# Dense parts of the row maxima, layer-norm scalars off VectorE, and a new order on all engines

## The chip, the cores and the metric

One Trainium2 chip. The kernel runs on 8 cores, one program on each, every core with its own share of the batches; the cores do not talk to each other. The metric is device time in microseconds (us) of the slowest core; smaller is better. The engines of a core are PE (TensorE), DVE (VectorE), ACT (ScalarE), POOL (GpSimd) and SP (SyncE, which only issues DMAs); SBUF is the on-chip memory that they share.

## What is computed

```
x  = x + attention(layernorm(x), ctx)        # x, ctx: 64 batches x 64 channels x 256 positions, float32
x  = x + ffn(layernorm(x))

attention:  q = Wq a + bq;  k = Wk c + bk;  v = Wv c + bv      # 8 heads of 8 channels
            q, k = rope(q), rope(k)                            # the first 4 channels of a head are rotated
            out = softmax(q k^T / sqrt(8)) v;   Wo out + bo
layernorm(x) = (x - mean) / sqrt(var + 1e-5)                   # over the last axis
ffn:        silu(mx(x) mx(Wg)^T) * (mx(x) mx(Wu)^T), then mx(inner) mx(Wd)^T
mx(.):      blocks of 32 along the last axis share a power-of-two scale; each element is rounded
            to a tiny float (x and inner: 3 mantissa bits, weights: 1)
```

## The kernel before

A core has 8 batches, worked on as 4 pairs. A pair fills the 128 partitions: 2 batches of 64 channels, 256 positions along the free axis. Steps with a number on the end are instances: `ln1_stats3` is the statistics of pair 3, `max8` the ninth score tile.

For each pair p: DVE takes the statistics of x (`ln1_stats`, `ln1_moments`) and makes minus the mean and var + eps of them, two operations on one column each (`ln1_scales`, L880 and L881). POOL raises the variance to the power −0.5 (`ln1_rstd`) and normalises (`normalise_x`). PE projects q and k in float32 (`project_qk`, L610) and v; ACT evacuates PSUM. The rotation is two multiplications and an addition: `first_rotation` for pair 0 on DVE, `rope` for pairs 1 to 3 on POOL (three stages a pair, so `rope3` to `rope5` belong to pair 2). q and k are then cut into three bf16 parts, high and middle on ACT (`high`, `middle`), the remainders between them on POOL (`rest`, `low`), and six products of the parts are stacked along the contraction axis, in `q_stack` and `k_stack`. The stacks of pair 0 are loaded straight from SBUF, half of the tiles on SP's queue (`stacks` 0 and 1), half on ACT's (`first_tiles`); those of pairs 1 to 3 go through DRAM, `parts_out` and then `stacks` on SP.

Attention works by batch (8 of them), each with 8 score tiles. `scores` (PE, L568) makes the scores of one tile in PSUM; DVE takes minus their row maxima (`max`, L888) into the tile `nm`. When the eight tiles of a batch are done, POOL cuts the 16 columns of maxima into a high, a middle and a low bf16 part, four operations in a chain (`cut_max`, 4 a batch; L1180 casts, L1184 subtracts); PE turns them (`turn_max`, L629), ACT evacuates them (L758), and SP loads them by DMA as three more rows of `q_stack` (`load_max`, L506). `scores_t` (PE, L582) then makes the transposed scores with the maximum already taken off, ACT takes the exponential (`exp`, L740), and `pv` (PE, L594) multiplies with v. The output of a pair is turned, divided by the row sums on DVE, turned back, projected and added to x (`residual`). The second layer norm and the quantised feed-forward follow, pair by pair: `ln2_*`, `x_*`, `gate_up`, `silu`, `inner`, `inter_*`, `down`, `finish`, `store`.

Beside all this the weights are quantised in 6 chunks of 128 x 1024: loaded by SP (`load_weights` i loads chunk i + 1, chunk 0 before the steps), block maxima, powers and their inverses on DVE (`w_amax` L1025, `w_power` L1030, `w_inverse` L1035), scaled on POOL (`w_scaled` L1208), then `w_anchor` (ACT), `w_round` (DVE L1043 and L1046), `w_add` (DVE L405), `w_subtract` (POOL L1217) and `w_quant` (POOL L1222).

The tile `nm` is float32 with five parts a batch (maximum, rest, high, middle, low). The three bf16 parts lie in the upper halves of float32 elements: every access to them is bf16 with a step of two elements. The lower halves are zeroed once by a memset on POOL.

The order on every engine is written out by hand in the table `AT`: for each kind of step a tuple of numbers, one for each instance. The program runs over `STEPS` numbers; at each, every engine issues its instances that are due, in a fixed order of kinds. An engine thus works through its own list in order, and semaphores make it wait for what another engine has to deliver. `AT` sets nothing but the orders: a step that waits holds up everything behind it on its engine or DMA queue. SP's queue is such a list too.

## Time and profile before

| | us |
|---|---|
| median of 3 runs (136.65 to 137.01) | 136.79 |
| the profiled execution, its own time | 137.09 |
| span of its slowest core (core 1), first to last instruction | 135.3 |
| spans of the 8 cores | 132.3 to 135.3 |

| engine, slowest core | busy us | share of the span |
|---|---|---|
| PE, matmuls | 104.1 | 77% |
| PE, weight loads (beside matmuls) | 54.2 | 40% |
| DVE | 109.8 | 81% |
| ACT | 81.3 | 60% |
| POOL | 94.5 | 70% |

A profile is one execution. Busy time counts instructions that run, not those that issue DMAs or wait. In the rows below a line such as L888 is a line of the kernel, `a<-b` is what it writes and reads, sizes are partitions x elements, and the bracket at the end is the idle time of the engine ahead of the instruction and what ended it. SPq and ACTq are the DMA queues of SP and ACT: the time there is that of issuing. The granted clock of TensorE is a share of its full speed, 2.4 GHz.

### The profile page before, as it was taken

The numbers are of one execution on the slowest core, as the hardware profiler recorded it, in microseconds if no ns is written. First come the engines' busy times: TensorE is split into PE (matmuls) and PEld (weight loads), VectorE is DVE, ScalarE is ACT, GpSimd is POOL, SyncE is SP. The second block draws the span as 40 slices with busy tenths as digits, with TensorE's granted clock in tenths as the row PEclk, the third lists the DMA queues.
The fourth block names the chain that finished last, engine by engine and source line by source line (L and its number), as shares of the span: only waits on it lengthen the run. The fifth ranks groups of instructions, "written<-read, shape, count | busy, mean of one in ns | idle before, by whom it ended". The sixth has DMA issues, their size and how long they took to land.

```text
span 135.3 us, 2282 instructions; the slowest of 8 cores (132.3 to 135.3 us)
## 1 busy us (share of the span) xinstructions
PE 104.1 (77%) x704; PEld 54.2 (40%) x704; DVE 109.8 (81%) x227; ACT 81.3 (60%) x154; POOL 94.5 (70%) x111
## 2 busy tenths in 40 slices
PE   0088679423689998999989999899999949495652
PEld 0066546111156334346533575443444523152330
DVE  5706997949897899699999898988969967999921
ACT  4023460940086889989979978889799621514120
POOL 7510379886999989999989885999777795155000
PEclk9999999955555999999999999999999995868655
DMA  4799404779474191348330400000000010001001
GB/s 107 154 322 255 140 7 85 185 220 208 97 246 127 27 202 43 95 126 171 62 113 0 116 8 0 0 8 4 0 2 7 0 39 0 0 0 39 12 32 39
DMA packets 13075, 11.16 MB, mean 82 GB/s; under 512 B 1531, under 2 KB 11387, under 8 KB 13063
## 3 DMA queue, kind: packets, MB, share of 16 engines
q1 hardware_dynamic: 12023, 10.61, 30.1%
q10 hardware_dynamic: 1040, 0.40, 1.5%
q8 instruction: 6, 0.10, 0.3%
q14 instruction: 6, 0.05, 0.1%
HBM read 7.21 MB, written 2.88 MB: 75 GB/s over the span
## 4 chain that ended last, share of the span: by engine, by line
PE 43%; DVE 24%; POOL 9%; issue 8%; ACT 7%; DMA 5%; ACTq 3%; DVEq 0%; POOLq 0%
DVE nm L888 10%; PE ps L610 8%; PE ps L594 8%; PE ps L568 7%; PE ps L582 6%; PE ps L670 5%; DMA k_stack<-parts_sb 5%; PE ps L688 3%; DVE q_stack L1049 3%; ACTq L457 2%; ACT probs L740 2%; ACT iq_t L776 2%; DVE w_am L1025 2%; PE ps L639 2%; POOL y L411 2%
## 5 line engine op out<-in xcount | busy, mean ns | idle before, releaser
L888 DVE TENSOR_REDUCE nm<-ps 128x2 f32<-128x512 f32 x64 | 40.9, 683 | 7.0 <-PE ps L568 6.7
L740 ACT ACTIVATE probs<-ps 128x512 f32<-128x512 f32 x64 | 36.1, 598 | 4.4 <-PE ps L582 2.9
L568 PE MATMUL ps<-k_stack,q_stack 96*128 96x256 bf16 x128 | 25.7, 299 | 7.6 <-DMA k_stack<-parts_sb 4.2
L582 PE MATMUL ps<-q_stack,k_stack 99*128 99x512 bf16 x64 | 22.8, 399 | 0.8 <-ACT probs L740 0.7
L568 PEld LDWEIGHTS ps<-k_stack,q_stack 96*128 96x128 bf16 x128 | 10.0, 103 | 22.4 <-DVE nm L888 7.9
L594 PE MATMUL ps<-probs,v_sb 128*32 128x256 f32 x256 | 18.0, 386 | 0.0
L610 PE MATMUL ps<-xn,w_attn_sb 128*128 128x256 f32 x16 | 8.9, 662 | 9.2 <-POOL xn L1129 9.2
L1217 POOL TENSOR_TENSOR w_r<-w_raw,w_anchor 128x1024 bf16<-128x1024 f32 x6 | 12.8, 2125 | 0.0
L1222 POOL TENSOR_TENSOR w_q<-w_r,w_pow 128x1024 bf16<-128x1024 bf16 x6 | 11.4, 1912 | 0.5 <-DVE w_r L1046 0.5
L1208 POOL TENSOR_TENSOR w_raw<-w_raw,w_inv 128x1024 f32<-128x1024 f32 x6 | 11.6, 1941 | 0.0
L803 ACT CAST parts_sb<-qk 128x768 bf16<-128x768 f32 (+1 forms) x8 | 5.8, 775 | 8.2 <-POOL qk L1159 6.9
L1124 POOL TENSOR_TENSOR rstd<-var,minus_half 128x1 f32<-128x1 f32 x4 | 2.6, 646 | 10.5 <-DVE var L881 10.5
L428 POOL TENSOR_TENSOR y<-inter,inv 128x512 f32<-128x512 f32 x6 | 6.4, 1060 | 4.6 <-DVE inv L976 4.5
L582 PEld LDWEIGHTS ps<-q_stack,k_stack 99*128 99x128 bf16 x64 | 6.1, 100 | 8.4 <-ACT probs L740 5.6
L610 PEld LDWEIGHTS ps<-xn,w_attn_sb 128*128 128x128 f32 x16 | 4.9, 327 | 11.4 <-issue 7.8
L817 ACT ACTIVATE tanh_sb<-ps 128x512 f32<-128x512 f32 x8 | 4.8, 598 | 7.2 <-PE ps L670 7.2
L594 PEld LDWEIGHTS ps<-probs,v_sb 128*32 128x32 f32 x256 | 6.3, 108 | 6.9 <-issue 3.7
L1180 POOL CAST nm<-nm 128x16 bf16<-128x16 f32 x16 | 6.9, 434 | 2.8 <-DVE nm L888 2.1
L610 PE MATMUL ps<-c_in,w_attn_sb 128*128 128x256 f32 x16 | 8.5, 633 | 0.0
L776 ACT COPY iq_t<-ps 128x512 bf16<-128x512 bf16 x8 | 4.7, 585 | 6.2 <-PE ps L679 6.1
L434 POOL TENSOR_TENSOR iq<-r,pow 128x512 bf16<-128x512 fp8e4 x6 | 6.4, 1074 | 2.2 <-DVE r L983 2.2
L688 PE MATMUL ps<-down_t,iq_t 128*128 128x256 bf16 x32 | 6.3, 361 | 1.7 <-ACT iq_t L776 1.5
(98 smaller groups left out, 215.8 us busy)
## 6 DMA issues: line engine op xcount, KB each, us to landing
parts_scratch<-parts_sb SPq DMA_DIRECT2D x12, 192.0 KB, 3.6
q_stack<-parts_scratch SPq DMA_DIRECT2D x12, 96.0 KB
k_stack<-parts_scratch SPq DMA_DIRECT2D x6, 192.0 KB
w_raw<-in_w_gate SPq DMA_DIRECT2D x2, 512.0 KB, 6.9
w_raw<-in_w_up SPq DMA_DIRECT2D x2, 512.0 KB, 6.7
w_raw<-in_w_down SPq DMA_DIRECT2D x2, 512.0 KB, 6.0
x_in<-in_x SPq DMA_DIRECT2D x4, 128.0 KB, 6.2
c_in<-in_ctx SPq DMA_DIRECT2D x4, 128.0 KB, 5.9
```

The lines of the kernel that those rows point to most:

```text
L568: mm = nc.tensor.matmul(ps[:, S_BANK + hh, qt * T:(qt + 1) * T], q_stack[0:STACK_ROWS, slot, hh, tile, qt * P:(qt + 1) * P], k_stack[0:STA ...
L582: nc.tensor.matmul(ps[:, T_BANK + kt, :], k_stack[0:SHIFT_ROWS, slot, tile, kt * P:(kt + 1) * P], q_stack[0:SHIFT_ROWS, slot, :, tile, :], ...
L594: mm = nc.tensor.matmul(ps[32 * j:32 * j + 32, O_BANK, g * T:(g + 1) * T], v_sb[:, p % 2, kt, 8 * b + 4 * g + j, :], probs[:, quad % 2, j ...
L610: nc.tensor.matmul(ps[:, M0 + i // 2, (i % 2) * T:(i % 2 + 1) * T], w_qk[:, i, :], src, start=True, stop=True).then_inc(s_qkp, 1)
L688: mm = nc.tensor.matmul(m2_half, iq_t[:, i // 4, (i % 4) * P:(i % 4 + 1) * P], down_t[:, i, :], start=(i == 0), stop=(i == 7))
L740: nc.scalar.activation(probs[:, (n // 4) % 2, (n // 2) % 2, n % 2, :], ps[:, T_BANK + n % 2, :], ACT.Exp, scale=HD ** -0.5).then_inc(s_exp, 1)
L776: nc.scalar.copy(iq_t[:, n, :], m2_bf[:, 0:HALF]).then_inc(s_iqe, 1)
L888: nc.vector.tensor_reduce(nm[:, b, NM.index("maximum"), at:at + NQ], ps[:, S_BANK + n % 2, :].rearrange("p (q k) -> p q k", q=NQ), AX.X, A ...
L1180: return nc.gpsimd.tensor_copy(nm_as_bf16(b, to), nm[:, b, NM.index(name), :])
L1208: nc.gpsimd.tensor_tensor(blocks(chunk(w_raw, c)), blocks(chunk(w_raw, c)), spread(chunk(w_inv, c, SCALES), SCALES), ALU.mult).then_inc(s_ ...
L1217: nc.gpsimd.tensor_tensor(w_r[:, c % 2, :], chunk(w_raw, c), w_anchor[:, c % 2, :], ALU.subtract).then_inc(s_wr, 1)
L1222: nc.gpsimd.tensor_tensor(blocks(chunk(w_q, c)), blocks(w_r[:, c % 2, :]), spread(chunk(w_pow, c, SCALES), SCALES), ALU.mult).then_inc(s_w ...
```

## The change

The tile `nm` keeps only the float32 maxima. Their remainder gets a tile `nm_rest`, and the three bf16 parts a dense tile `nm_parts`; the memset goes, with the wait for it, and `turn_max` reads the dense tile. The layer norms no longer make minus the mean: `normalise_x` and `normalise_x2` subtract the mean as it stands. var + eps moves from DVE to POOL (`ln1_var`, `ln2_var`), so DVE loses two one-column operations for each layer norm of a pair, 16 in all, and POOL gains 8; the wait for the previous `normalise_x2` moves up to `ln2_moments`. And `AT` is written anew for every engine, with 294 steps where there were 298. In SP's list the loads of pairs 2 and 3 and weight chunk 3 (`load_weights` 2) stand ahead of the first tiles, and `parts_out` 1 ahead of `load_max` 1. In POOL's list `w_scaled0` stands between the stages of pair 1's rope, `rope3` to `rope5` among the cuts of pair 1 and of the first maxima, and `normalise_x3` behind `w_subtract0` and `w_scaled1`. In DVE's list `w_amax3` stands ahead of `max0`, and `w_amax4`, `w_power3`, `w_power4` and `w_inverse2` ahead of `max8`. On PE, `pv` 1 and 2 and scores 24 and 25 stand ahead of `scores_t8`.

The diff; of the table, the entries of which something is said, of the long ones their first line of values:

```diff
--- before.py
+++ after.py
@@ -49,8 +49,6 @@
 TILE_ROWS = 2 * 2 * HD
 SLOTS = 4
 
-NM = ("maximum", "rest", "high", "middle", "low")
-
 BLOCK = 32
 EPS = 1e-5
 EXPONENT = 0x7F800000
@@ -70,106 +68,106 @@
...
-    "load_weights": (3, 8, 29, 30, 48),
-    "load_inputs": (4, 5, 6, 7),
-    "parts_out": (40, 65, 107),
-    "stacks": (23, 31, 50, 54, 82, 96, 126, 148),
-    "load_max": (47, 64, 92, 118, 136, 159, 191, 206),
...
+    "load_weights": (6, 7, 9, 27, 51),
+    "load_inputs": (3, 4, 5, 8),
+    "parts_out": (42, 63, 110),
+    "stacks": (22, 28, 54, 58, 81, 101, 129, 152),
+    "load_max": (50, 73, 91, 121, 143, 159, 184, 210),
...
     "scores_t": (
-        53, 54, 57, 58, 64, 67, 69, 73, 75, 78, 79, 82, 83, 92, 93, 95, 101, 102, 107, 114, 117, 119, 123, 124, 127,
...
+        55, 57, 59, 63, 67, 69, 74, 75, 82, 83, 86, 88, 92, 93, 98, 100, 102, 106, 113, 114, 118, 122, 124, 126, 130,
...
     "scores": (
-        30, 31, 32, 33, 34, 35, 36, 37, 43, 44, 47, 48, 49, 50, 51, 52, 61, 63, 65, 66, 68, 70, 72, 74, 77, 80, 81, 84,
...
+        28, 29, 30, 31, 32, 36, 39, 40, 41, 42, 50, 51, 52, 53, 54, 56, 64, 65, 68, 70, 72, 73, 76, 77, 80, 81, 85, 87,
...
     "pv": (
-        71, 76, 85, 87, 97, 98, 99, 108, 121, 122, 140, 141, 146, 150, 154, 155, 175, 176, 177, 181, 194, 195, 206,
...
+        71, 78, 79, 84, 95, 96, 104, 108, 128, 129, 133, 139, 144, 145, 157, 158, 171, 172, 179, 180, 192, 198, 205,
...
-    "project_qk": (6, 8, 14, 19, 25, 28, 55, 60),
...
+    "project_qk": (6, 9, 15, 18, 24, 27, 58, 61),
...
-    "first_tiles": (25, 38),
-    "high": (14, 31, 51, 81),
-    "middle": (19, 35, 58, 97),
...
+    "first_tiles": (25, 40),
+    "high": (15, 31, 52, 92),
+    "middle": (18, 38, 59, 102),
...
     "max": (
-        31, 32, 33, 34, 35, 36, 38, 39, 44, 45, 48, 49, 50, 51, 52, 53, 62, 64, 65, 67, 69, 71, 74, 76, 80, 81, 83, 88,
...
+        29, 30, 31, 35, 36, 38, 40, 41, 49, 50, 51, 52, 53, 54, 55, 57, 65, 68, 69, 71, 73, 75, 76, 78, 83, 84, 86, 88,
...
     "cut_max": (
-        41, 43, 44, 45, 55, 57, 58, 60, 79, 85, 87, 88, 107, 108, 109, 110, 122, 126, 127, 128, 141, 142, 143, 146,
...
+        42, 43, 44, 46, 58, 59, 60, 61, 84, 85, 86, 88, 110, 112, 113, 115, 127, 128, 136, 137, 143, 144, 145, 146,
...
-    "ln1_stats": (0, 10, 17, 23),
-    "ln1_moments": (1, 11, 18, 25),
-    "ln1_scales": (2, 12, 21, 30),
...
-    "ln2_moments": (167, 203, 236, 259),
-    "ln2_scales": (168, 204, 237, 260),
...
-    "w_add": (42, 60, 122, 143, 179, 195),
-    "w_round": (40, 56, 58, 87, 114, 141, 142, 160, 169, 193, 194, 223),
-    "w_anchor": (36, 54, 112, 139, 150, 155),
-    "normalise_x": (3, 14, 24, 42),
...
-    "w_scaled": (30, 35, 80, 111, 116, 136),
-    "w_subtract": (51, 63, 129, 147, 187, 199),
...
-    "w_amax": (13, 24, 29, 41, 54, 77),
-    "w_power": (16, 26, 37, 61, 85, 86),
-    "w_inverse": (27, 28, 59, 109, 110, 111),
...
-    "rope": (25, 27, 29, 46, 48, 49, 69, 72, 76),
...
+    "ln1_stats": (0, 11, 17, 32),
+    "ln1_moments": (1, 12, 20, 37),
+    "ln1_var": (1, 13, 21, 38),
...
+    "ln2_moments": (157, 191, 236, 256),
+    "ln2_var": (167, 192, 238, 257),
...
+    "w_add": (42, 60, 126, 142, 175, 206),
+    "w_round": (34, 58, 59, 96, 115, 136, 137, 159, 172, 197, 198, 222),
+    "w_anchor": (30, 56, 105, 129, 145, 164),
+    "normalise_x": (3, 15, 23, 56),
...
+    "w_scaled": (27, 52, 70, 116, 121, 138),
+    "w_subtract": (50, 89, 129, 147, 182, 213),
...
+    "w_amax": (13, 22, 27, 28, 45, 79),
+    "w_power": (23, 24, 33, 46, 47, 105),
+    "w_inverse": (25, 26, 48, 110, 111, 114),
...
+    "rope": (24, 28, 29, 31, 39, 45, 75, 78, 80),
...
-STEPS = 298
+STEPS = 294
...
@@ -224,7 +222,6 @@
         c_in = sb("c_in", [P, PAIRS, T])
         bn1 = sb("bn1", [P, PAIRS, 6])
         mv1 = sb("mv1", [P, PAIRS, 2])
-        minus_mean1 = sb("minus_mean1", [P, PAIRS, 1])
         var1 = sb("var1", [P, PAIRS, 1])
         rstd1 = sb("rstd1", [P, PAIRS, 1])
         xn = sb("xn", [P, 2, T])
@@ -238,7 +235,9 @@
         q_stack = sb("q_stack", [P, SLOTS, 2, TILES, T], BF16)
         k_stack = sb("k_stack", [P, SLOTS, TILES, T], BF16)
         v_sb = sb("v_sb", [P, 2, NQ, 2 * HEADS, 32])
-        nm = sb("nm", [P, 2, len(NM), NQ * HEADS])
+        nm = sb("nm", [P, 2, NQ * HEADS])
+        nm_rest = sb("nm_rest", [P, 2, NQ * HEADS])
+        nm_parts = sb("nm_parts", [P, 2, PARTS, NQ * HEADS], BF16)
         nm_t = sb("nm_t", [PARTS * NQ * HEADS, 2, P], BF16)
         probs = sb("probs", [P, 2, 2, NQ, 2 * T])
         o_sb = sb("o_sb", [P, 2, 2, 2 * T])
@@ -250,7 +249,6 @@
         x2 = sb("x2", [P, PAIRS, T])
         bn2 = sb("bn2", [P, 6])
         mv2 = sb("mv2", [P, 2])
-        minus_mean2 = sb("minus_mean2", [P, 1])
         var2 = sb("var2", [P, 1])
         rstd2 = sb("rstd2", [P, 1])
         xn2 = sb("xn2", [P, T])
@@ -625,8 +623,9 @@
                     pe.wait_ge(s_ident, 4)
                 pe.wait_ge(s_nml, 2 * p + b + 1)
                 take(M2, frees=(s_nme, 2 * p + b + 1))
-                upper_halves = nm[:, b, NM.index("high"):, :].rearrange("p r h -> p (r h)").bitcast(BF16)[:, 1::2]
-                nc.tensor.transpose(m2_bf[0:PARTS * NQ * HEADS, 0:P], upper_halves, ident[:, :]).then_inc(s_nmt, 1)
+                nc.tensor.transpose(m2_bf[0:PARTS * NQ * HEADS, 0:P],
+                                    nm_parts[:, b, :, :].rearrange("p r h -> p (r h)"), ident[:, :]
+                                    ).then_inc(s_nmt, 1)
 
             def turn_out(p):
 
@@ -875,17 +874,12 @@
                 dve.wait_ge(s_bn1, p + 1)
                 nc.vector.bn_aggr(mv1[:, p, :], bn1[:, p, :]).then_inc(s_mv1, 1)
 
-            def ln1_scales(p):
-                dve.wait_ge(s_mv1, p + 1)
-                nc.vector.tensor_scalar(minus_mean1[:, p, :], mv1[:, p, 0:1], -1.0, None, ALU.mult)
-                nc.vector.tensor_scalar(var1[:, p, :], mv1[:, p, 1:2], EPS, None, ALU.add).then_inc(s_var1, 1)
-
             def head_max(n):
                 b, at = (n // 8) % 2, NQ * (TILES * (n % 2) + (n % 8) // 2)
                 dve.wait_ge(s_s, n + 1)
                 if n % 8 == 0:
                     wait(dve, s_nmr, n // 8 - 1)
-                nc.vector.tensor_reduce(nm[:, b, NM.index("maximum"), at:at + NQ],
+                nc.vector.tensor_reduce(nm[:, b, at:at + NQ],
                                         ps[:, S_BANK + n % 2, :].rearrange("p (q k) -> p q k", q=NQ),
                                         AX.X, ALU.max, negate=True).then_inc(s_max, 1)
 
@@ -917,13 +911,8 @@
 
             def ln2_moments(p):
                 dve.wait_ge(s_bn2, p + 1)
+                wait(dve, s_xn2, p)
                 nc.vector.bn_aggr(mv2[:, :], bn2[:, :]).then_inc(s_mv2, 1)
-
-            def ln2_scales(p):
-                dve.wait_ge(s_mv2, p + 1)
-                wait(dve, s_xn2, p)
-                nc.vector.tensor_scalar(minus_mean2[:, :], mv2[:, 0:1], -1.0, None, ALU.mult)
-                nc.vector.tensor_scalar(var2[:, :], mv2[:, 1:2], EPS, None, ALU.add).then_inc(s_var2, 1)
 
             def x_amax(p):
                 dve.wait_ge(s_xn2, p + 1)
@@ -1056,8 +1045,6 @@
                     ln1_stats(p)
                 for p in due(step, "ln1_moments"):
                     ln1_moments(p)
-                for p in due(step, "ln1_scales"):
-                    ln1_scales(p)
                 for p in due(step, "invert"):
                     invert_sums(p)
                 for p in due(step, "divide"):
@@ -1068,8 +1055,6 @@
                     ln2_stats(p)
                 for p in due(step, "ln2_moments"):
                     ln2_moments(p)
-                for p in due(step, "ln2_scales"):
-                    ln2_scales(p)
                 for p in due(step, "x_amax"):
                     x_amax(p)
                 for p in due(step, "x_power"):
@@ -1119,6 +1104,10 @@
 
         @block.gpsimd
         def _(pool):
+            def ln1_var(p):
+                pool.wait_ge(s_mv1, p + 1)
+                nc.gpsimd.tensor_scalar(var1[:, p, :], mv1[:, p, 1:2], EPS, None, ALU.add).then_inc(s_var1, 1)
+
             def ln1_rstd(p):
                 pool.wait_ge(s_var1, p + 1)
                 nc.gpsimd.tensor_tensor(rstd1[:, p, :], var1[:, p, :], minus_half[:, :], ALU.pow).then_inc(s_rstd1, 1)
@@ -1126,8 +1115,12 @@
             def normalise_x(p):
                 wait(pool, s_qkp, 4 * (p - 1))
                 pool.wait_ge(s_rstd1, p + 1)
-                nc.gpsimd.tensor_scalar(xn[:, p % 2, :], x_in[:, p, :], minus_mean1[:, p, :], rstd1[:, p, :],
-                                        ALU.add, ALU.mult).then_inc(s_xn, 1)
+                nc.gpsimd.tensor_scalar(xn[:, p % 2, :], x_in[:, p, :], mv1[:, p, 0:1], rstd1[:, p, :],
+                                        ALU.subtract, ALU.mult).then_inc(s_xn, 1)
+
+            def ln2_var(p):
+                pool.wait_ge(s_mv2, p + 1)
+                nc.gpsimd.tensor_scalar(var2[:, :], mv2[:, 1:2], EPS, None, ALU.add).then_inc(s_var2, 1)
 
             def ln2_rstd(p):
                 pool.wait_ge(s_var2, p + 1)
@@ -1136,8 +1129,8 @@
             def normalise_x2(p):
                 wait(pool, s_y1, p)
                 pool.wait_ge(s_rstd2, p + 1)
-                nc.gpsimd.tensor_scalar(xn2[:, :], x2[:, p, :], minus_mean2[:, :], rstd2[:, :],
-                                        ALU.add, ALU.mult).then_inc(s_xn2, 1)
+                nc.gpsimd.tensor_scalar(xn2[:, :], x2[:, p, :], mv2[:, 0:1], rstd2[:, :],
+                                        ALU.subtract, ALU.mult).then_inc(s_xn2, 1)
 
             def rope(p, stage):
                 if stage == 0:
@@ -1171,37 +1164,24 @@
                 nc.gpsimd.tensor_tensor(parts[:, p % 2, LOW], qk_rest[:, :, :], parts[:, p % 2, MIDDLE],
                                         ALU.subtract).then_inc(s_low[p], 1)
 
-            def nm_as_bf16(b, name):
-
-                return nm[:, b, NM.index(name), :].bitcast(BF16)[:, 1::2]
-
-            def nm_round(b, name, to):
-
-                return nc.gpsimd.tensor_copy(nm_as_bf16(b, to), nm[:, b, NM.index(name), :])
-
-            def nm_subtract(b, first, second, to):
-
-                return nc.gpsimd.tensor_tensor(to, nm[:, b, NM.index(first), :], nm[:, b, NM.index(second), :],
-                                               ALU.subtract)
-
             def cut_max(p, b, stage):
 
                 n = 2 * p + b
+                maximum, rest = nm[:, b, :], nm_rest[:, b, :]
+                high, middle, low = (nm_parts[:, b, r, :] for r in range(PARTS))
                 if stage == 0:
                     pool.wait_ge(s_max, 8 * n + 8)
                     wait(pool, s_nmt, n - 1)
-                    if n == 0:
-                        pool.wait_ge(s_zero, 3)
-                    nm_round(b, "maximum", "high").then_inc(s_nmh, 1)
+                    nc.gpsimd.tensor_copy(high, maximum).then_inc(s_nmh, 1)
                 elif stage == 1:
                     pool.wait_ge(s_nmh, n + 1)
-                    nm_subtract(b, "maximum", "high", nm[:, b, NM.index("rest"), :]).then_inc(s_nmr, 1)
+                    nc.gpsimd.tensor_tensor(rest, maximum, high, ALU.subtract).then_inc(s_nmr, 1)
                 elif stage == 2:
                     pool.wait_ge(s_nmr, n + 1)
-                    nm_round(b, "rest", "middle").then_inc(s_nmm, 1)
+                    nc.gpsimd.tensor_copy(middle, rest).then_inc(s_nmm, 1)
                 else:
                     pool.wait_ge(s_nmm, n + 1)
-                    nm_subtract(b, "rest", "middle", nm_as_bf16(b, "low")).then_inc(s_nml, 1)
+                    nc.gpsimd.tensor_tensor(low, rest, middle, ALU.subtract).then_inc(s_nml, 1)
 
             def weight_scaled(c):
                 pool.wait_ge(s_winv, c + 1)
@@ -1232,10 +1212,13 @@
             nc.gpsimd.tensor_copy(ident[:, :], ident_f[:, :]).then_inc(s_ident, 1)
             for parity in range(2):
                 nc.gpsimd.memset(v_sb[:, parity, :, :, :], 1.0).then_inc(s_zero, 1)
-            nc.gpsimd.memset(nm[:, :, NM.index("high"):, :], 0.0).then_inc(s_zero, 1)
             for step in range(STEPS):
+                for p in due(step, "ln1_var"):
+                    ln1_var(p)
                 for p in due(step, "ln1_rstd"):
                     ln1_rstd(p)
+                for p in due(step, "ln2_var"):
+                    ln2_var(p)
                 for p in due(step, "ln2_rstd"):
                     ln2_rstd(p)
                 for p in due(step, "normalise_x"):
```

## Rows read from the trace of the kernel before

**Rows 1.** The page, its head.
```profile
span 135.3 us, 2282 instructions; the slowest of 8 cores (132.3 to 135.3 us)
```

**Rows 2.** The page, chain that ended last, shares of the span by engine.
```profile
PE 43%; DVE 24%; POOL 9%; issue 8%; ACT 7%; DMA 5%; ACTq 3%; DVEq 0%; POOLq 0%
```

**Rows 3.** Stages, core 1: width, PE, PEld, DVE, ACT, POOL busy, clock, DMA, GB/s.
```profile
23.00:45.00 22.00, 14.13 (x52) 6.53 (x50) 17.70 (x28) 10.79 (x20) 19.26 (x21) 0.61 0.64 170
...
45.00:66.00 21.00, 19.52 (x181) 9.94 (x179) 19.18 (x36) 18.83 (x36) 19.94 (x23) 1.00 0.51 118
```

**Rows 4.** DVE's timeline, core 1: start, us, instruction [idle before <- releaser].
```profile
23.57 3.80 DVE L888 TENSOR_REDUCE nm<-ps 128x2 f32<-128x512 f32 x6 [0.83 <-PE ps L568]
...
27.28 0.98 DVE L1030 TENSOR_SCALAR w_pow<-w_am 128x32 int32<-128x32 int32 x1
...
30.24 1.29 DVE L888 TENSOR_REDUCE nm<-ps 128x2 f32<-128x512 f32 x2 [1.97 <-PE ps L568]
...
31.78 1.21 DVE L1025 TENSOR_REDUCE w_am<-w_raw 128x32 f32<-128x1024 f32 x1
...
34.04 1.28 DVE L888 TENSOR_REDUCE nm<-ps 128x2 f32<-128x512 f32 x2
```

**Rows 5.** Timelines, core 1, queues of SP and ACT, then PE: start, us, instruction.
```profile
22.58 0.57 SPq L477 DMA_DIRECT2D w_raw<-in_w_up  x1
...
30.40 0.93 ACTq L459 DMA_DIRECT2D k_stack<-parts_sb  x1
...
29.59 1.03 PE L568 MATMUL ps<-k_stack,q_stack 96*128 96x256 bf16 x4 [3.04 <-DMA k_stack<-parts_sb]
...
37.79 1.12 PE L568 MATMUL ps<-k_stack,q_stack 96*128 96x256 bf16 x4 [0.35 <-DVE nm L888]
```

**Rows 6.** DVE's timeline, core 7.
```profile
31.50 1.28 DVE L888 TENSOR_REDUCE nm<-ps 128x2 f32<-128x512 f32 x2
```

**Rows 7.** Instructions on tile nm: duration ns min/median/max, from to.
```profile
L1180 POOL CAST nm<-nm x16: 201/242/1189, 31.6 to 88.6; 128x16 bf16<-128x16 f32 x16
...
L1184 POOL TENSOR_TENSOR nm<-nm x16: 214/224/1220, 32.4 to 89.9; 128x16 f32<-128x16 f32 x8, 128x16 bf16<-128x16 f32 x8
```

**Rows 8.** Groups by line: busy us, mean ns of one | idle before.
```profile
L881 DVE TENSOR_SCALAR var<-mv 128x1 f32<-128x1 f32 x4 | 0.6, 142 | 0.0
...
L872 DVE BATCH_NORM_STATS2 bn<-x_in 128x6 f32<-128x256 f32 x4 | 1.6, 407 | 0.0
```

**Rows 9.** POOL's timeline, core 1.
```profile
26.32 1.91 POOL L1208 TENSOR_TENSOR w_raw<-w_raw,w_inv 128x1024 f32<-128x1024 f32 x1
...
31.60 0.33 POOL L1180 CAST nm<-nm 128x16 bf16<-128x16 f32 x1 [1.75 <-DVE nm L888]
...
37.65 2.12 POOL L1217 TENSOR_TENSOR w_r<-w_raw,w_anchor 128x1024 bf16<-128x1024 f32 x1
...
43.02 1.15 POOL L1171 TENSOR_TENSOR parts_sb<-qk_rest,parts_sb 128x512 bf16<-128x512 f32 x1
```

**Rows 10.** PE's timeline, core 1.
```profile
39.55 1.06 PE L610 MATMUL ps<-xn,w_attn_sb 128*128 128x256 f32 x2
...
48.44 0.38 PE L582 MATMUL ps<-q_stack,k_stack 99*128 99x512 bf16 x1
```

**Rows 11.** Timeline, core 1: SP's queue, then PE's weight load.
```profile
44.79 0.80 SPq L506 DMA_DIRECT2D q_stack<-nm_t  x1
...
59.40 3.58 SPq L484 DMA_DIRECT2D parts_scratch<-parts_sb  x4
...
63.03 0.90 SPq L506 DMA_DIRECT2D q_stack<-nm_t  x1
...
66.01 0.10 PEld L582 LDWEIGHTS ps<-q_stack,k_stack 99*128 99x128 bf16 x1 [0.16 <-DMA q_stack<-nm_t]
```

**Rows 12.** The page, costliest groups: busy us, mean ns of one | idle before.
```profile
L568 PE MATMUL ps<-k_stack,q_stack 96*128 96x256 bf16 x128 | 25.7, 299 | 7.6 <-DMA k_stack<-parts_sb 4.2
...
L594 PE MATMUL ps<-probs,v_sb 128*32 128x256 f32 x256 | 18.0, 386 | 0.0
```

96 lines of the change are left out of this document (48 added, 48 removed), and 18 rows, old and new, of the table AT.

## The prediction, on record before the result

> **What bounds the kernel now.** I read the page's head first: the slowest core spans 135.3 us, the quickest 132.3 [rows 1]. The profiled execution's own time is 137.09 us, so 1.79 us lie outside the span; the median of the runs shown is 136.79, 0.30 below the profiled one. I build the sum on 137.09 and take 0.30 off at the end.
>
> The chain of the page says that no engine alone sets the end: PE holds 43% of it, DVE 24%, the rest is POOL, ACT, DMA and issue [rows 2]. So a faster instruction is worth nothing unless the stage that it stands in waits for it, and the stages come next. From 45 to 66 us PE is busy for 19.52 of 21 us at the full granted clock (1.00, 2.4 GHz): 1.48 us are free at most. From 23 to 45 us it is another kernel: PE is busy for 14.13 of 22 us at a granted clock of 0.61, so most of the time at 1.2 GHz, and DVE for 17.70 [rows 3]. That early stage is where time can come from.
>
> DVE's timeline shows what happens in it [rows 4]. The first six row maxima end at 27.37. The tiny w_power op behind them takes 0.98 us, and then DVE waits 1.97 us for PE. PE waits 3.04 us for a DMA into k_stack; that transfer competes with a weight chunk that SP issues at 22.58 [rows 5]. Maxima 6 and 7 start at 30.24, weight work follows, and max8 starts at 34.04. Core 7 starts it at 31.50 [rows 6]: the same program got through this place 2.54 us sooner, and the difference of the spans is 3.0. So I take the early stage as what makes core 1 the slowest.
>
> **The change part by part.**
>
> *A, tiles and one-column ops.* The 32 small POOL ops on nm now write dense bf16 where they wrote every second one. The cast (strided output) takes 0.201 us at its shortest, the subtraction whose outputs are partly dense f32 0.214 [rows 7]: the strided form costs nothing that shows, so dense saves 0; both ends of the bound are 0 ± 0.01 each, 0.3 us in all if everything were on the path. One memset goes, ahead of all work. DVE loses 16 one-column ops of 0.142 us [rows 8], 2.3 us by durations, less in effect, as neighbours overlap. POOL gains 8, and for a small POOL op the nearest rows are those on nm: 0.20 when free, 1.19 to 1.22 when held [rows 7]. Only pair 0's at the start and pair 3's at the end are on the path: there DVE gives up two ops (0.2) and POOL adds one (0.2). I take 0, bounds −0.2 (the op is hidden) and +1.0 (one is held). Cover in the middle: PE's own work, which fills 45 to 66; without it each pair would pay its op.
>
> A page would make it dearer. "GPSIMD Engine Reference" of the Trainium skill, section Engine selection, puts elementwise work on VectorE and calls GPSIMD about half as fast for two inputs, near line rate for one. Doubled from DVE's row, an estimate by that page, the moved op would be 0.28, and the sum 0.1 to 0.2 higher. The row on nm says that a fixed cost near 0.20 rules a column op, so I stay with 0.
>
> *B, the early stage.* SP now issues one of the two weight chunks before the first tiles, not right behind them. If the k_stack load then lands in time, DVE's wait of 1.97 goes. If POOL runs no long op under w_power, its 0.98 shrinks to about the 0.14 of a small op, 0.84 less. Against that DVE does more before max8: ln1_stats3 (0.41 [rows 8]), and ln1_moments3, w_power3, w_power4 and w_inverse2 at about 0.15 each, 0.6. Also w_amax3 (1.21 [rows 4]) goes ahead of max0, where DVE waits only 0.83, 0.38 later, and w_amax4 takes its old place. Sum: −1.97 − 0.84 + 0.41 + 0.6 + 0.38 = −1.4, so max8 at 32.6. That is the good end.
>
> Three things work against it. First, the holds. w_power's 0.98 ends just when POOL's 1.91 us op from 26.32 ends (28.23) [rows 9]. In the new order POOL's gap of 1.75 us ahead of cut_max0 [rows 9] is filled with pair 2's rope, and three tiny DVE weight ops stand ahead of max8. Two held by POOL ops of about 1.15 cost 2 × (1.15 − 0.14) = 2.0: with the rest undone, −1.4 + 2.0 = +0.6. Second, w_scaled0 now stands before the end of pair 1's rope, 1.91 us, and ACT's middle1 and first_tiles1 wait behind it, so the batch-1 loads on ACT start up to 1.9 us later. The last of them was issued at 30.40 and its matmuls started at 37.79 without waiting for it [rows 5]: 7.4 us apart. PE's long wait ended 29.59 − 22.58 = 7.0 us after the chunk was issued, and the load that it waited for had left ACT's queue just behind the chunk. Take 1.4 (PE sooner) and 1.9 (load later) from 7.4 and 4.1 are left: enough if a quiet load takes the 2.95 of part D, up to 2.9 short if it takes 7.0. Third, normalise_x3 moves behind w_subtract0 (2.12) and a w_scaled (1.91) [rows 9], while PE uses its result at 39.55 [rows 10]; cut_max0 to 3 end near 33.5 at best, plus 4.03, plus the normalising itself: about 38. So no more than about 1.4 can be kept, and nothing if the cuts are held. The ends are −1.4 and, by the holds, +0.6 (a load 2.9 short would make it −1.4 + 2.9 = +1.5, which I leave to the range, as one chunk less stands ahead of it); I take their middle, −0.4.
>
> On that transfer "DMA: Bandwidth & Descriptors" of the Trainium skill, section Issuing engines are not separate DMA queues, holds that transfers from different issuers run on the same 16 engines and interleave. The trace agrees: SP's chunk and ACT's load of k_stack are on different issuers, and the load came in about 7 us behind the chunk.
>
> *C, 45 to 109 us.* Here the order on every engine is dealt anew around the same work. PE has 1.48 us free in 45 to 66 [rows 3]. All of it won is −1.5; a fifth is −0.3; a few waits more of the kind of 0.3 to 0.5 would be +0.5. I take −0.3.
>
> *D, SP's queue.* parts_out1 (four DMAs, 3.58 us of issuing [rows 11]) moves ahead of load_max1, which was issued at 44.79. What stands behind load_max1: scores_t8, on PE at 48.44 [rows 10], and all that PE has after it. From issue to PE is 66.0 − 63.03 = 2.95 [rows 11], so there was 0.70 of room. The store waits for low1, ready at 43.02 + 1.15 = 44.17 [rows 9]. Then load_max1 leaves at 47.75 and lands at 50.70. PE now has pv1, pv2 and two scores more ahead of scores_t8: 2 × 18.0/32 + 2 × 25.7/64 = 1.9 [rows 12], so it would come at 50.3, and the stall is 0.4. If the store leaves only at 45.59, when SP was free before, it is 1.8; if POOL, with its gap filled, has low1 ready sooner, 0. I take +0.2.
>
> *E, the tail.* The order of DVE, ACT and PE behind pair 3's layer norm is nearly the old one, with the same work; 0, within the bounds of A.
>
> Sum: 0 − 0.4 − 0.3 + 0.2 + 0 = −0.5, so 136.6 against the profiled 137.09, and 136.3 against the median.
>
> **The rivals.** About 0.3% (0.4 us) is what a measurement of this kernel can tell from no change.
>
> *Held weight ops (slower).* The DMA wait goes, but w_power3, w_power4 and w_inverse2 are held by POOL's rope. For it: the 0.98. Against it: a hold needs a long POOL op under way just then. Price: B at +0.6 in place of −0.4, so 137.3. It decides from two held ops on. "GPSIMD Engine Reference" of the Trainium skill, section Key points, says that GPSIMD shares its SBUF interfaces with VectorE and contends with DVE instructions in a two-port mode or with two inputs in SBUF. The trace agrees as to the effect, with 0.98 against 0.142 and 1.22 against 0.214.
>
> *The parts store ahead of load_max1 (slower).* D at +1.8 and B, C halved (−0.35): 136.79 + 1.45 = 138.2 at the worst, 137.3 with half of the stall. It decides when the store starts after about 44.5. Against it: PE's 1.9 us of other work.
>
> *No change.* What B wins ahead of max8 is given back, as PE at the low clock sets the pace of batch 1 and POOL delivers normalise_x3 no sooner; C cancels D: 136.8.
>
> *The larger gain.* B reaches −1.4 and C −0.3: 135.2 to 135.4. For it stands core 7's 31.50.
>
> **How the numbers follow.** Forecast (136.3) 0.36, larger gain 0.07, no change 0.25, held ops 0.20, parts store 0.12. The first two give faster 0.43, the third same 0.25, the last two slower 0.32. The range runs from the larger gain's side with a little more of C, 134.8, to the parts store with most of its stall, 138.0, and what it leaves out on both sides together is under 2 in 10. As both signs hold much of the chance: the forecast alone has 135.7 to 136.4.
>
> **What would show it.** In the changed kernel's profile: B, max8 on the slowest core at 32.5 to 33.7, DVE's idle time ahead of max6 under 0.5, the small weight ops under 0.3 each; D, PE idle at most 0.4 for q_stack ahead of scores_t8; C, PE above 19.7 busy in the 21 us behind max16; A, each var op on POOL near 0.2. The prediction is wrong if the small ops take near 1 us, if PE waits for batch 1's k_stack, or if scores_t8 waits over 1 us for load_max1.

## The result, and the profile of the changed kernel

The changed kernel takes 143.2 us (median of 4 runs, 142.71 to 144.69), the kernel before 136.72 beside it: 1.0488 times as long, interval 1.0405 to 1.0572. It is slower by 6.5 us, and outside the range. The profiled execution took 142.71, with 1.81 outside its span. This program has a second, slower state in some executions; ratios and intervals here and below leave such executions out.

The page of the changed kernel: head, PE's and POOL's busy time, shares of the chain that ended last.

```profile
span 140.9 us, 2272 instructions; the slowest of 8 cores (138.1 to 140.9 us)
...
PE 103.0 (73%) x704; PEld 52.7 (37%) x704; DVE 109.7 (78%) x211; ACT 81.7 (58%) x154; POOL 102.1 (72%) x118
...
PE 29%; DVE 25%; POOL 13%; issue 13%; ACT 9%; DMA 7%; ACTq 1%; POOLq 0%; DVEq 0%
```

All cores are slower: the quickest span was 132.3 [rows 1], now 138.1. In the mean of the eight cores the span grew by 6.5 us: `max16` starts 4.8 later (46.9 for 42.1), from there to the start of the last `finish` takes 0.9 more (89.5 for 88.6), and the rest, the last store above all, 0.8 more. DVE has 16 instructions fewer and is as busy as before on the slowest core (109.7 for 109.8). POOL has 7 more and is 7.6 us busier; its share of the chain rose from 9% to 13% [rows 2].

All instances of the two normalising steps in the changed kernel, core 7 (its slowest): minimum, median and maximum in ns, first and last start.

```profile
L1118 POOL TENSOR_SCALAR xn<-x_in,mv,rstd x4: 1222/1236/1726, 6.7 to 41.9; 128x256 f32<-128x256 f32 x4
L1132 POOL TENSOR_SCALAR xn<-x,mv,rstd x4: 1229/1234/1234, 83.8 to 118.7; 128x256 f32<-128x256 f32 x4
```

The same two steps in the kernel before, core 7:

```profile
L1129 POOL TENSOR_SCALAR xn<-x_in,minus_mean,rstd x4: 553/554/555, 6.6 to 29.5; 128x256 f32<-128x256 f32 x4
L1139 POOL TENSOR_SCALAR xn<-x,minus_mean,rstd x4: 553/554/554, 77.1 to 111.3; 128x256 f32<-128x256 f32 x4
```

The step that now subtracts the mean takes 1.23 us where the one that added minus the mean took 0.55. Eight of them are 5.4 us of POOL's 7.6.

Where it shows first: the timeline of the changed kernel, core 7 (start, us, instruction, idle before and its releaser). The first rows are POOL, DVE, PE and ACT's queue around pair 1's normalise; from 27 us on, PE and DVE up to max16.

```profile
14.06 0.23 POOL L1109 TENSOR_SCALAR var<-mv 128x1 f32<-128x1 f32 x1 [6.10 <-DVE mv L875]
...
15.05 1.73 POOL L1118 TENSOR_SCALAR xn<-x_in,mv,rstd 128x256 f32<-128x256 f32 x1
...
14.99 0.68 DVE L996 TENSOR_TENSOR qk<-qk_cos,qk_sin 128x512 f32<-128x512 f32 x1
...
16.83 1.22 PE L608 MATMUL ps<-xn,w_attn_sb 128*128 128x256 f32 x2 [2.42 <-POOL xn L1118]
...
20.89 1.17 ACTq L455 DMA_DIRECT2D q_stack<-parts_sb  x1
...
27.64 1.00 PE L566 MATMUL ps<-k_stack,q_stack 96*128 96x256 bf16 x4 [4.40 <-DMA k_stack<-parts_sb]
...
28.25 0.69 DVE L882 TENSOR_REDUCE nm<-ps 128x2 f32<-128x512 f32 x1 [3.91 <-PE ps L566]
...
29.20 0.98 DVE L1019 TENSOR_SCALAR w_pow<-w_am 128x32 int32<-128x32 int32 x1
...
37.36 1.27 DVE L882 TENSOR_REDUCE nm<-ps 128x2 f32<-128x512 f32 x2
...
42.59 0.61 PE L580 MATMUL ps<-q_stack,k_stack 99*128 99x512 bf16 x1 [0.89 <-DMA q_stack<-nm_t]
...
48.57 2.48 DVE L882 TENSOR_REDUCE nm<-ps 128x2 f32<-128x512 f32 x4 [2.29 <-PE ps L566]
```

The same place in the kernel before, core 7:

```profile
14.18 0.55 POOL L1129 TENSOR_SCALAR xn<-x_in,minus_mean,rstd 128x256 f32<-128x256 f32 x1
...
14.48 0.79 DVE L1007 TENSOR_TENSOR qk<-qk_cos,qk_sin 128x512 f32<-128x512 f32 x1
...
14.78 0.70 PE L610 MATMUL ps<-xn,w_attn_sb 128*128 128x256 f32 x2 [1.66 <-POOL xn L1129]
...
18.28 1.26 ACTq L457 DMA_DIRECT2D q_stack<-parts_sb  x1
...
29.13 1.03 PE L568 MATMUL ps<-k_stack,q_stack 96*128 96x256 bf16 x4 [1.54 <-DMA k_stack<-parts_sb]
...
40.91 3.68 DVE L888 TENSOR_REDUCE nm<-ps 128x2 f32<-128x512 f32 x6
```

This is the chain to read. Pair 1's normalise starts 0.87 later (pair 0's own 1.24 and the var op lie ahead), and takes 1.73, as DVE's rotation add runs beside it. So PE begins pair 1's projection at 16.83 for 14.78, ACT's evacuation of it is late, and behind that, on ACT's queue, the loads of pair 0's first tiles leave at 20.89 for 18.28. They run into the weight chunk's traffic, and PE waits 4.40 us for k_stack. Only two row maxima are done before that wait, where the kernel before had eight on this core ahead of its wait of 1.54 (on core 1 six, ahead of one of 3.04 [rows 5]). So max8 starts at 37.36 for 31.50 [rows 6] and max16 at 48.57 for 40.91. Core 7 was the quickest before and is the slowest now, so its 7.7 us are more than the mean of 4.8.

Two windows of the changed kernel, core 7, up to max16 and the 21 us behind it: width, PE, PEld, DVE, ACT, POOL busy, granted clock, DMA share, GB/s.

```profile
23.00:48.50 25.50, 13.83 (x48) 5.92 (x45) 17.48 (x28) 11.72 (x21) 21.19 (x24) 0.60 0.52 129
48.50:69.50 21.00, 20.56 (x180) 9.46 (x181) 19.79 (x35) 17.78 (x34) 19.20 (x21) 1.00 0.50 116
```

Cut at max16, the early stage is 25.5 us wide on this core, for 22 on core 1 before (17.9 on core 7), at the same low granted clock (0.60 for 0.61 [rows 3]; 1.2 GHz most of the time). In the 21 us behind max16 PE is denser than before, 20.56 us busy for 19.52.

### The profile page after: what moved, and what is told of

Same layout as the page of the kernel before. It is cut to its first block, busy times and chain, and to the rows that moved or that the text cites. A ratio compares the mean times of both kernels' runs of the same rounds, so it can differ in the third digit from the quotient of the medians.

```text
span 140.9 us, 2272 instructions; the slowest of 8 cores (138.1 to 140.9 us)
## 1 busy us (share of the span) xinstructions
PE 103.0 (73%) x704; PEld 52.7 (37%) x704; DVE 109.7 (78%) x211; ACT 81.7 (58%) x154; POOL 102.1 (72%) x118
## 4 chain that ended last, share of the span: by engine, by line
PE 29%; DVE 25%; POOL 13%; issue 13%; ACT 9%; DMA 7%; ACTq 1%; POOLq 0%; DVEq 0%
DVE nm L882 11%; PE ps L608 8%; PE ps L580 5%; PE ps L566 5%; PE ps L592 5%; DMA k_stack<-parts_sb 3%; DMA q_stack<-nm_t 3%; ACT probs L739 3%; POOL w_q L1202 3%; DVE q_stack L1038 3%; POOL xn L1132 2%; POOL xn L1118 2%; PE ps L638 1%; PE ps L687 1%; POOL rstd L1127 1%
## 5 line engine op out<-in xcount | busy, mean ns | idle before, releaser
L608 PE MATMUL ps<-xn,w_attn_sb 128*128 128x256 f32 x16 | 8.1, 602 | 10.6 <-POOL xn L1118 10.5
L785 ACT ACTIVATE qk_raw<-ps,tables_sb 128x256 f32<-128x256 f32 x8 | 3.4, 472 | 13.0 <-PE ps L608 8.9
L608 PEld LDWEIGHTS ps<-xn,w_attn_sb 128*128 128x128 f32 x16 | 4.4, 299 | 12.6 <-issue 8.5
L1109 POOL TENSOR_SCALAR var<-mv 128x1 f32<-128x1 f32 x4 | 1.3, 333 | 10.2 <-DVE mv L875 10.2
L403 DVE TENSOR_TENSOR w_raw<-w_raw,w_anchor 128x1024 f32<-128x1024 f32 x6 | 8.2, 1359 | 0.0
L823 ACT ACTIVATE w_anchor<-w_raw 128x1024 bf16<-128x1024 bf16 x6 | 6.4, 1066 | 2.2 <-POOL w_raw L1188 2.2
L608 PE MATMUL ps<-c_in,w_attn_sb 128*128 128x256 f32 x16 | 7.6, 570 | 0.0
```

The costliest lines, as they stand in the source:

```text
L403: ops.tensor_tensor(y, y, w_anchor[:, c % 2, :], ALU.add).then_inc(done, 1)
L608: nc.tensor.matmul(ps[:, M0 + i // 2, (i % 2) * T:(i % 2 + 1) * T], w_qk[:, i, :], src, start=True, stop=True).then_inc(s_qkp, 1)
```

## The experiments

The kernel before ran again beside every group of experiments, with medians of 136.53 to 136.7; a ratio, with its 95% interval, is to the one beside it. The first question is which of the four parts (dense tile, new order, var + eps on POOL, subtraction) makes the 6.5 us; the second, by which way.

### The subtraction

Edit 1, in the changed kernel, in both normalising steps (what is normalised is then wrong, the mean being added):

```diff
-                                        ALU.subtract, ALU.mult).then_inc(s_xn, 1)
+                                        ALU.add, ALU.mult).then_inc(s_xn, 1)
```

> The changed kernel with one word changed in each of the two normalising operations on POOL: the mean is added, not subtracted, so what is normalised is wrong and the time is all that is read. Operands, order and every wait stay as in the changed kernel. Theory 1 (the subtract form costs POOL 1.24 us in place of 0.55, and its 0.7 us, twice ahead of the first tiles, is what holds up the early stage): each normalising operation takes 0.55 us again, max8 on the slowest core starts near 32 to 34 us, and the time falls to 136 to 138. Theory 2 (the new order itself loses the time, whatever the normalising costs): the operation may be quicker, but the time stays at 141 to 143. If reading the mean out of the two-column moments tile is what makes it slow, the operation stays at 1.24 us and the time does not move.

Edit 2, in the kernel before, whose order stays; the same in LN2, the second layer norm; minus the mean is not made on DVE:

```diff
-                nc.gpsimd.tensor_scalar(xn[:, p % 2, :], x_in[:, p, :], minus_mean1[:, p, :], rstd1[:, p, :],
-                                        ALU.add, ALU.mult).then_inc(s_xn, 1)
+                nc.gpsimd.tensor_scalar(xn[:, p % 2, :], x_in[:, p, :], mv1[:, p, 0:1], rstd1[:, p, :],
+                                        ALU.subtract, ALU.mult).then_inc(s_xn, 1)
```

> The kernel before, with one part of the change alone: minus the mean is no longer made, and POOL subtracts the mean (var + eps stays on DVE, old tiles, old order). Theory 1: 0.7 us more on each of the 8 normalising operations; those of pairs 0 and 1 hold up the first tiles by 1.4 to 2, and the tail pays 0.7 once: 139 to 142. Theory 2: the old order absorbs it, 136.5 to 137.5.

Edit 1 gives 138.4 us (1.0138, 1.0098 to 1.0179), edit 2 141.45 (1.039, 1.0322 to 1.0458). The two steps after edit 1, core 7:

```profile
L1118 POOL TENSOR_SCALAR xn<-x_in,mv,rstd x4: 552/562/1059, 6.7 to 38.7; 128x256 f32<-128x256 f32 x4
L1132 POOL TENSOR_SCALAR xn<-x,mv,rstd x4: 553/553/554, 81.2 to 115.7; 128x256 f32<-128x256 f32 x4
```

Same operands, same place, another operation: 0.55 again. So it is the operation and not the new operand. It is worth 143.2 − 138.4 = 4.8 us in the new order. In the old, edit 2 costs 141.45 − 136.62 = 4.8, net of the 8 operations that DVE saves. One of edit 1's still takes 1.06, which the next pair explains; the time is 0.4 above what I had expected. In the mean of the cores' spans the subtraction costs 4.5 us in the new order: 2.3 ahead of max16, 1.4 from there to the last `finish`, 0.8 by the last store, which lands late in the changed kernel and not after edit 1 (last section).

### Minus the mean back on DVE, and the clash

Edit 3 is the changed kernel with minus the mean made on DVE again and added, var + eps still on POOL. Edit 4 puts three idle one-column operations on DVE behind pair 1's, so that DVE's rotation add starts later.

```diff
                 nc.vector.tensor_scalar(minus_mean1[:, p, :], mv1[:, p, 0:1], -1.0, None, ALU.mult).then_inc(s_mm1, 1)
+                if p == 1:
+                    for i in range(3):
+                        nc.vector.tensor_scalar(spare[:, i:i + 1], mv1[:, p, 0:1], -1.0, None, ALU.mult)
```

> The changed kernel with minus the mean made on DVE again (8 one-column operations, right behind the moments) and added in the normalising; dense parts, var on POOL and the new order stay. Theory 1: 136 to 138, within 0.5 of the kernel that adds the mean. Theory 2: 141 to 144.

> The kernel with minus the mean back on DVE (139.1), and three idle one-column operations on DVE behind the moments of pair 1, some 0.2 us in all, so that DVE's addition of the first rotation starts after POOL's normalising of pair 1 and not during it. Theory 3: the normalising of pair 1 takes 0.55 us in place of 1.10, the first loads on ACT's queue leave 0.4 us sooner, and the time falls by 0.5 to 2, to 137 to 138.6, although DVE has more to do. Theory 4: the time stays or rises by 0.1 to 0.2: 139 to 139.4.

139.13 us (1.0184, 1.0131 to 1.0237) without the idle operations, 0.7 above edit 1 where I had expected 0.5 at most, and 138.47 (1.0119, 1.0093 to 1.0146) with them. LN1's normalise (the first layer norm's) in each, core 7:

```profile
L1135 POOL TENSOR_SCALAR xn<-x_in,minus_mean,rstd x4: 553/554/1108, 6.7 to 38.7; 128x256 f32<-128x256 f32 x4
```

```profile
L1139 POOL TENSOR_SCALAR xn<-x_in,minus_mean,rstd x4: 550/553/553, 6.7 to 38.2; 128x256 f32<-128x256 f32 x4
```

DVE has more to do in the second, and pair 1's normalise is not held any more. It is 0.7 us quicker in the median, with intervals that just overlap; in the profiles the mean span is 1.3 less. A float32 add on DVE that started 0.17 us behind it doubled POOL's operation. The Trainium skill ("GPSIMD Engine Reference", Key points) says that GPSIMD shares its SBUF interfaces with VectorE and contends with DVE instructions that have two inputs in SBUF, as the add has. The trace agrees, with 1.11 against 0.55.

### The order and the dense tile

> The kernel before with nothing but the new order on all engines: old tiles, var and minus the mean on DVE, mean added. Theory 1: 135 to 138, the order is worth little either way. Theory 2: 141 to 144, most of the loss is here.

> The kernel before with the dense tile alone: the parts of the maxima in tiles of their own, the memset gone; scalars and order as before. Prediction's part A and every theory: within 0.3% of before, 136.2 to 137.0; the casts on nm at their shortest 0.19 to 0.21 us as before. A theory that the dense tile costs (or saves) what remains between the changed kernel with the mean added (138.4) and the new order alone (137.06) expects 137.5 to 138.

> The new order with the dense tile, minus the mean and var + eps still on DVE: all of the change but the scalars. If the scalars carry all of the loss: within 0.5 of the new order alone, 136.5 to 137.5. If the dense tile carries the rest: 138 to 138.5.

The kernel before with the new `AT` alone: 137.06 us (1.0035, 1.0004 to 1.0066). With the dense tile alone: 136.61 (1.0005, 0.9985 to 1.0025). With both: 137.53 (1.0059, 1.0036 to 1.0082). The dense tile alone is worth nothing that shows, the new order costs about half a microsecond to one.

### var + eps on POOL alone

The kernel before, in its own order, with the var operations moved from DVE to just ahead of POOL's power, minus the mean still made on DVE:

```diff
                 for p in due(step, "ln1_rstd"):
+                    ln1_var(p)
                     ln1_rstd(p)
```

> The kernel before with var + eps moved from DVE to POOL, 8 small operations, and nothing else; minus the mean stays on DVE and is added. Theory 3 (a small operation moved from DVE to POOL lets a long DVE operation start earlier, and it then meets the normalising of pair 1 on the shared memory path, which holds one of the two for 0.5 us): 136.5 to 138.5, with one normalising operation of pair 0 or 1 above 0.9 us wherever the time is above 137.3. Theory 4 (the 8 operations cost 0.1 to 0.2 us each on the path, no more): 136.6 to 137.2 and all normalising operations at 0.55.

139.91 us (1.0228, 1.0202 to 1.0253): 3.3 us from eight operations, 0.22 each when free, and more than either of my expectations. Its timeline, core 2 (its slowest): POOL, DVE, PE, ACT's queue.

```profile
14.48 1.06 POOL L1139 TENSOR_SCALAR xn<-x_in,minus_mean,rstd 128x256 f32<-128x256 f32 x1 [0.18 <-POOL rstd L1133]
...
14.57 0.70 DVE L1008 TENSOR_TENSOR qk<-qk_cos,qk_sin 128x512 f32<-128x512 f32 x1
...
15.60 1.22 PE L612 MATMUL ps<-xn,w_attn_sb 128*128 128x256 f32 x2 [2.44 <-POOL xn L1139]
...
19.66 1.29 ACTq L459 DMA_DIRECT2D q_stack<-parts_sb  x1
...
30.84 1.03 PE L570 MATMUL ps<-k_stack,q_stack 96*128 96x256 bf16 x4 [4.38 <-DMA k_stack<-parts_sb]
```

It is the changed kernel's chain again without its subtraction: a normalise that starts at 14.48 (14.18 on core 7 before) is held beside DVE's add, loads leave at 19.66, PE waits 4.38. That chain is not all: in the mean of the cores max16 comes 2.2 us later than before, and 1.1 more is lost between max16 and the last `finish`, where no run takes it apart.

### Lateness alone

To see what a late normalise of pair 1 costs by itself, four idle one-column operations stand ahead of it on POOL in the kernel before:

```diff
+                if p == 1:
+                    for i in range(4):
+                        nc.gpsimd.tensor_scalar(spare[:, i:i + 1], minus_half[:, :], 1.0, None, ALU.add)
```

> The kernel before with four idle one-column operations on POOL ahead of the normalising of pair 1, 4 x 0.2 us and nothing else. Theory (what the moved and dearer operations cost is their lateness at pair 1: PE's second projection, ACT's second evacuation and with it the first tiles' loads on ACT's queue come later, into the weight chunks' traffic): 0.8 to 1.0 us late at pair 1 costs 2 to 4 us at the end, 138.5 to 140.5. If lateness there is worth no more than itself: 137.0 to 137.7.

138.91 us (1.0181, 1.0143 to 1.0219), with PE waiting 4.35 us for k_stack on core 1, for 3.04 before. The normalise starts at 15.21 on core 7, 1.03 late (and takes 0.72), and that makes 2.4 us of the time, all of it ahead of max16: the place multiplies. So lateness here is enough by itself to bring the long wait and the loss.

### Where the subtraction costs

The kernel before with the subtraction in LN1 of pairs 0 and 1 alone, and with it in LN2 of all pairs alone; the second's edit in LN2, against the first:

```diff
-                if p in ():
+                if p in (0, 1, 2, 3):
                     nc.gpsimd.tensor_scalar(xn2[:, :], x2[:, p, :], mv2[:, 0:1], rstd2[:, :],
                                             ALU.subtract, ALU.mult).then_inc(s_xn2, 1)
```

> The kernel before with the mean subtracted (old order, var on DVE, minus the mean still made) in the first layer norm of pairs 0 and 1 alone: 2 of the 8 normalising operations. If the early stage is where the 4.8 us of the subtract form are lost: 139.5 to 141. If all eight count alike (0.6 each): 137.5 to 138.

> The kernel before with the mean subtracted in the second layer norm alone, all 4 pairs. If the early stage carries the loss: pair 3's alone is on the path, 0.7, and perhaps 0.3 from pair 0's in the full middle: 137.1 to 137.8. If all eight count alike: 139.

138.74 us (1.0155, 1.0119 to 1.0191) and 140.33 (1.0299, 1.0256 to 1.0342). The first lies between my two expectations and near a late pair 1's 138.91; the second is a miss of mine by 2.5 us, as I held LN2 to be covered. LN2's rows in it, core 1, first the step, then who waited for the tile (us, times):

```profile
L1145 POOL TENSOR_SCALAR xn<-x,mv,rstd x4: 1224/1224/1227, 77.7 to 113.8; 128x256 f32<-128x256 f32 x4
...
  DVE am L931: 2.8, 4
```

DVE's `x_amax` waits for each of the four, 2.8 us in all; the kernel before waits there once on every core, for 0.2. (The changed kernel, in its new order, waits two or three times, 1.4 to 2.3 in all.) Three cores lost another 1.6 us between exp32 and exp48; why they did is open. The two costs lie in different stages: the first run loses 2.7 ahead of max16 and nothing behind it in the mean of the cores, the second 0.4 and 3.0, edit 2 2.7 and 2.7. The times add up to 2.2 + 3.8 = 6.0, more than the 4.8 of edit 2; no run shows where that difference goes.

### Taking the transfer's wait away from the changed kernel

Two edits of the table, each in the changed kernel: the first tiles' loads on ACT ahead of its second evacuation, and weight chunk 4 behind the loads on SP.

```diff
-    "first_tiles": (25, 40),
+    "first_tiles": (21, 40),
```

```diff
-    "load_weights": (6, 7, 9, 27, 51),
+    "load_weights": (6, 7, 9, 29, 51),
```

> The changed kernel with the first tiles of batch 0 one place sooner in ACT's list, ahead of the second evacuation of pair 1 (which waits for the late normalising of pair 1). Theory (the late normalising costs what it does because ACT issues these loads only behind that evacuation): the loads leave ACT's queue near 19 us in place of 20.9, PE's wait of 4.4 us for k_stack shrinks below 2.5, and the time falls by 1.5 to 4, to 139 to 141.7; the second evacuation comes up to 2.5 us later and pair 1's rope with it, which may give 1 back. If the loads are slow because of what else is on the DMA engines, whenever they start: 142.5 to 143.5.

> The changed kernel with weight chunk 4 issued by SP behind the tiles of batch 1 and not between those of batch 0 and batch 1. If the chunk's traffic is what stretches the loads of batch 0 on ACT's queue: PE's wait of 4.4 us for k_stack falls below 3, and the time by 1 to 2.5, to 140.7 to 142.2. If the late start alone is it: within 0.5 of the changed kernel, 142.7 to 143.7.

144.51 us (1.0568, 1.0506 to 1.0631) and 143.12 (1.0473, 1.0425 to 1.0521): the first is 1.3 us above the changed kernel, with intervals that overlap, where I had expected a gain; the second is no quicker. In the first, core 7, PE now waits for the evacuation instead:

```profile
24.81 0.92 PE L608 MATMUL ps<-xn,w_attn_sb 128*128 128x256 f32 x2 [2.58 <-ACT qk_rot L785]
```

`project_qk` stands ahead of the scores in PE's list, so scores0 went from 22.63 to 26.38. In the second the wait is gone on this core and max8 starts 3.5 us sooner, but max16 only 2.05 (0.9 in the mean of the cores). Its POOL and DVE, core 7:

```profile
31.37 2.10 POOL L1164 TENSOR_TENSOR parts_sb<-qk_rest,parts_sb 128x512 bf16<-128x512 f32 x1
33.42 0.19 POOL L1175 CAST nm_parts<-nm 128x16 bf16<-128x16 f32 x1
...
33.86 1.28 DVE L882 TENSOR_REDUCE nm<-ps 128x2 f32<-128x512 f32 x2
...
46.52 2.48 DVE L882 TENSOR_REDUCE nm<-ps 128x2 f32<-128x512 f32 x4 [2.23 <-PE ps L566]
```

The way to max16 does not go through max8 here but through max7: POOL cuts batch 0's maxima, PE turns them, `load_max0` brings them back, `scores_t0` starts. max7 ends at 31.19, yet the cut waits until 33.42 for POOL's `low` of pair 1, held to 2.10. What is left of the gain goes behind max16: on the same core PE later waits 1.05 us for another cut (75.96) and DVE 0.96 for LN2. Cores 0 and 7 end no sooner than the slowest of the changed kernel; on both the last store lands 3.1 us after its issue.

### The held weight operations

The forecast's first rival, in the new order with the dense tile: `w_amax4`, `w_power3`, `w_power4` and `w_inverse2` moved behind max15.

```diff
-    "w_amax": (13, 22, 27, 28, 45, 79),
-    "w_power": (23, 24, 33, 46, 47, 105),
-    "w_inverse": (25, 26, 48, 110, 111, 114),
+    "w_amax": (13, 22, 27, 28, 57, 79),
+    "w_power": (23, 24, 33, 57, 57, 105),
+    "w_inverse": (25, 26, 57, 110, 111, 114),
```

> The dense tile in the new order (137.5) with w_amax4, w_power3, w_power4 and w_inverse2 moved back behind max15 in DVE's list. The prediction's first rival (tiny weight operations ahead of max8 are held by POOL and make DVE late): max8 2.0 us sooner, near 31.7, and the time down by 1 to 2, to 135.5 to 136.5. If PE at the low clock sets the pace anyway: 137.2 to 137.8.

Ratio 1.0035 (0.9991 to 1.008), from 3 of its 12 executions, against 1.0059 with them in place. Its DVE on core 1, whose span was 134.1 us:

```profile
31.48 1.27 DVE L889 TENSOR_REDUCE nm<-ps 128x2 f32<-128x512 f32 x2
34.53 1.29 DVE L889 TENSOR_REDUCE nm<-ps 128x2 f32<-128x512 f32 x2 [1.78 <-PE ps L568]
```

max8 is 2.1 us sooner than with them in place (33.55), and then DVE waits 1.78 for PE. max7 ends where it did (29.86), max16 starts 0.6 sooner. The operations were held, and it cost little, if anything: the two intervals overlap.

### Chunks moved in the old order

The kernel before with the dense tile, and in SP's list one weight chunk ahead of the first tiles, one behind:

```diff
-    "load_weights": (3, 8, 29, 30, 48),
+    "load_weights": (3, 8, 9, 32, 48),
```

> The old order with the dense tile and nothing of the rest but the weight chunks on SP's queue: chunk 3 ahead of the first tiles, chunk 4 behind the tiles of batch 1. The prediction's part B (the transfer that PE waits for competes with the chunks): PE's waits for k_stack ahead of max6 and max8 (1.5 to 3.0 us) fall below 0.5, max8 near 31.5 on every core, the spans of all cores near 132.3 to 133, and the time 0.5 to 1.5 less than before: 135.1 to 136.1. If the early waits are hidden or come from elsewhere: 136.4 to 136.9.

135.13 us (0.9901, 0.9864 to 0.9937): 1% quicker than the kernel before. Its head, then PE and SP's queue, core 1:

```profile
span 133.2 us, 2277 instructions; the slowest of 8 cores (132.5 to 133.2 us)
```

```profile
26.66 1.12 PE L568 MATMUL ps<-k_stack,q_stack 96*128 96x256 bf16 x4 [0.35 <-DVE nm L889]
28.98 1.12 PE L568 MATMUL ps<-k_stack,q_stack 96*128 96x256 bf16 x4 [1.20 <-DVE nm L889]
...
26.90 0.57 SPq L477 DMA_DIRECT2D w_raw<-in_w_down  x1
```

The chunk is issued at 26.90 for 22.58 [rows 5]. PE waits for no k_stack on this core and four others, and on the other three once, ahead of scores0, for 0.7 to 1.4. All eight cores come within 0.9 us of the quickest before (132.3 [rows 1]). The same kernel with `w_amax3` moved from ahead of max8 to behind max15 as well:

```diff
-    "w_amax": (13, 24, 29, 41, 54, 77),
+    "w_amax": (13, 24, 29, 54, 54, 77),
```

> The old order with the dense tile and the two weight chunks moved on SP's queue (135.13), and w_amax3 moved behind max15 in DVE's list, too. If DVE's weight work ahead of max8 is what bounds the early stage once the loads are in time: max8 1.1 us sooner, 134.2 to 134.8. If PE at the low clock sets the pace from there, or batch 1's loads do: 134.9 to 135.4.

136.86 us (1.0023, 1.0006 to 1.004): 1.7 slower than without, and above both of my expectations. On core 1 max8 starts 1.0 sooner and max7 ends where it did; the work now stands ahead of max16, which starts at 42.57 for 41.28. The slowest core, 6, takes 1.6 more behind max16 than without, for which no run shows a reason.

## Why the prediction was wrong, step by step

The failed step is A: "The change part by part", tiles and one-column ops, taken as 0 with bounds −0.2 and +1.0. It failed in three places.

- The changed form of the normalise was not priced at all. The diff shows `ALU.subtract` for `ALU.add`; I counted added and removed instructions and took a changed one for the same. It is +0.68 us each, eight times, and +4.8 us in the time, most of the 6.5.
- "Only pair 0's at the start and pair 3's at the end are on the path": pair 1's is on it too, by PE's projection, ACT's evacuation and the loads that stand behind it on ACT's queue. var + eps on POOL, a swap of 0.2 for 0.2 by my sum, costs 3.3 in the old order, about two thirds of it ahead of max16. In the new one it is 139.13 − 137.53 = 1.6, by edit 3 against the order with the dense tile.
- "Cover in the middle: PE's own work": in the old order DVE waits for each of the longer normalises of LN2 (2.8 us over four on core 1), whatever PE has to do meanwhile, and the subtraction there alone costs 3.8. In the changed kernel less of it is left, 1.4 us in the mean of the cores.

Along one way the parts are: new order and dense tile +0.9, var on POOL +1.6, minus the mean off DVE −0.7 (138.4 against 139.13, with intervals that overlap), subtraction +4.8; in all 6.6, for 6.5 measured. Each is the difference of two neighbours on that way, so they are bound to add up; on another way the sizes differ, as var on POOL does.

B had the right mechanism and the wrong milestone. The chunk's traffic does set PE's k_stack wait: moved in the old order, it frees 1.5 us. In the new order with the dense tile nothing of that came: max16 starts 1.2 us later than before in the mean of the cores (0.6 sooner on core 1), where I took −0.4. In the changed kernel chunk 4 still leaves SP at 22.88, beside the late loads, and the wait on core 7, 1.54 ahead of scores8, became 4.40 ahead of scores2. My sum then went to max8, by adding and taking off DVE's operations ahead of it. The runs with the weight operations or `w_amax3` moved show that max8 can be moved by 1 to 2 us with little or nothing gained: max7, and POOL's cut behind it, lead on. The kernel before shows it too: on core 5 PE waits 4.14 us for k_stack, but ahead of scores8, and the core spans 133.0; core 1 waits 3.04 ahead of scores6, and spans 135.3.

```profile
31.72 1.03 PE L568 MATMUL ps<-k_stack,q_stack 96*128 96x256 bf16 x4 [4.14 <-DMA k_stack<-parts_sb]
```

That POOL's filled gap would delay the cut was seen in B, as a hold, but not that the cut carries the stage.

The held weight operations happened (0.98 and 2 in 0.93 in the changed kernel) and are not the cause. The hold that costs stands at pair 1's normalise, where I had not looked for one.

C, −0.3: in the new order with the dense tile, max16 to the start of the last `finish` takes 88.2 us in the mean of the cores, where the kernel before takes 88.6; so −0.4, with −1.1 to +0.1 on single cores. That was right, and the gain is smaller than what the early stage loses. D, +0.2: `scores_t8` waits 0.41 and 0.32 us on two cores and not on the others, core 7 among them; the rival of the parts store did not come. (D's 66.0 − 63.03 is 2.97 and not 2.95, which changes nothing.) The dense tile alone is 0, as forecast. E's tail was taken as the old one with the bounds of A: normalise there is 0.68 longer too.

Of what was to show the forecast wrong, small operations near 1 us came, and a wait of PE for k_stack, though for batch 0's and not batch 1's. The var operations are 0.23 as said, one held to 0.64: a price that was right and told nothing. The 0.28 that the prediction set beside it doubles DVE's row, which is a ratio for two inputs; the operation reads one.

## What to carry to other kernels

Price every changed operand and ALU operation of a kept instruction like a new instruction, and bound it by more than a factor of two where no row shows that form (here it was 2.2). Before an operation is called covered, follow its result through every engine and DMA queue to the next transfer: a few tenths at the head of such a chain can come out as microseconds. Sum towards the milestone that the next stage really waits for, not towards the next one in an engine's list.

## What the runs showed of the hardware

POOL's two-operation tensor-scalar on 128x256 float32 takes 0.55 us as add and multiply and 1.23 as subtract and multiply, with the same operands. Why is not shown.

Which side of a clash paid went with who started when: in the kernel before, POOL's normalise started 0.30 us ahead of DVE's add and took 0.55, the add 0.79; started 0.09 ahead (var on POOL) it took 1.06 and the add 0.70.

In the changed kernel's profile the last store landed 2.65 to 3.24 us after its issue on six of the cores, and 1.71 and 1.72 on the two others, where the kernel before has 1.72 to 1.76 on all. That is 0.9 to 1.5 us of those six spans, but one of the two others spans 140.5 of the slowest's 140.9, so it costs 0.4 in that execution. It is seen too in the two experiments on the transfer's wait, the only other runs with the subtraction in the new order; its cause is open.
